# Attention probabilities and layer norm rows transposed by DMA, with feed-forward work begun inside the attention stage

### Which function is being tuned?

```
xn = layernorm(x)
# gated unit with a feature-by-feature attention (needs row sums of softmax(q^T k))
h = silu(norm(xn) @ W_hidden + b);  v, gate = split(h)
qk = silu(norm(xn) @ W_qk + b);     q = qk*gamma0 + beta0;  k = qk*gamma1 + beta1
attn = softmax(q^T k / n)                                # 2048 x 2048
s = (v * sum(attn, -1) * gate) @ W_out + b_out + xn
# two layers of local attention and a gated feed-forward
y = xn
for l in 0, 1:
    hh = shift_token(y);  q, k, v = split(hh @ wqkv[l])  # 8 heads of 64
    q, k = rotary(l2norm(q)), rotary(l2norm(k))
    y = y + local_attention(q, k, v, window 512, one look back) @ wo[l]
    hh = layernorm(shift_token(y)) @ w1[l] + b1[l];  a, g = split(hh)
    y = y + (a * gelu(g)) @ w2[l] + b2[l]
out = x + s * silu(y)
```

### What was edited?

The probabilities of a step are transposed by one DMA from SBUF to SBUF (layout of PT changed to match), in place of TensorE transposes and ScalarE copies; the exponential of step j waits for the DMA of step j-2. The rows of the layer norm are transposed by two DMAs per 128 rows; their normalisation moves to GpSimd for the first 1536 rows, and so do gain and bias for the first 1024. The layer norm of rows 1024 to 1535 moves into the 64 steps. All G and WX units now lie within the steps (WX in halves of eight matmuls). The freed PSUM banks give four pG banks in layer 0, and three score buffers in layer 1. The first 12 units of the feed-forward (W1) stand beside the last output projections. W_out is loaded in halves, the first at the end of the hidden product, before the projections. The order of W1 units changes, and with it when the later weights W1B and W2T are asked for.

```diff
+    order, later = [], {}
+    for t, s in enumerate([29, 32, 35, 38, 44, 46, 49, 51, 54, 56, 59, 61]):
+        for d, what in ((0, "HL"), (2, "LS"), (3, "LN"), (4, "XT")):
+            later.setdefault(s + d, []).append((what, t))
+    later.setdefault(44, []).append(("LE", 0))
+    later.setdefault(57, []).append(("LE", 1))
     for j in range(NJ):
         g, it = divmod(j, 4)
         w, r = divmod(j, 16)
         order.append(("S", j))
+        if l == 0:
+            if j:
+                order.append(("R", j - 1))
         if it == 1 and g >= 1:
             order.append(("PV", g - 1))
+        order += [("G", j) if l == 0 else ("WX", j // 2, j % 2), ("N", j)]
+        if l == 0:
+            order.append(("GS", j))
+        elif j % 2:
+            order.append(("WA", j // 2))
         if w >= 1 and 3 <= r < 11:
             t, half = divmod(r - 3, 2)
+            order.append(("WO", 4 * (w - 1) + t, half))
+        if w >= 1 and 5 <= r < 13 and r % 2:
+            order.append(("XO", 4 * (w - 1) + (r - 5) // 2))
+        order += later.get(j, [])
+    if l == 0:
+        order.append(("R", NJ - 1))
+    order += later[64] + [("W1", 0)] + later[65]
+    order += [("PV", NG - 1), ("W1", 1), ("LE", 2)]
+    for t in range(12, 16):
+        order += [("WO", t, 0), ("WO", t, 1), ("XO", t)]
+    order += [("HL", 12), ("HL", 13), ("W1", 2), ("W1", 3), ("LS", 12), ("LS", 13),
+              ("LN", 12), ("LN", 13), ("W1", 4), ("XT", 12), ("XT", 13), ("HL", 14), ("HL", 15),
+              ("W1", 5), ("LS", 14), ("LS", 15), ("LN", 14), ("LN", 15), ("W1", 6),
+              ("XT", 14), ("XT", 15), ("W1", 7), ("W1", 8), ("LE", 3)]
+    return order + [("W1", i) for i in range(9, W1_EARLY)]
...
-    order = [(m, c) for m in range(3) for c in (0, 1)]
-    order += [(m, 2) for m in range(3)] + [(m, 3) for m in range(3)]
-    return order + [(m, c) for m in range(3, KH) for c in range(4)]
+    order = [(m, c) for m in range(4) for c in range(3)] + [(m, 3) for m in range(4)]
+    return order + [(m, c) for m in range(4, KH) for c in range(4)]
...
-        self.WOUT = at("WOUT", (128, 16, D), BF16, 133 * K)
+        self.WOUT = [at("WOUTA", (128, 16, 512), BF16, 53 * K),
+                     at("WOUTB", (128, 16, 512), BF16, 133 * K)]
...
+        s0, g0 = banks(("pS0", (128, 2, 1024), F32), ("pG0", (128, 4, 512), F32))
+        s1, g1 = banks(("pS1", (128, 3, 1024), F32), ("pG1", (128, 2, 512), F32))
+        self.pS, self.pG = [s0, s1], [g0, g1]
...
+            if what == "N":
+                j = item[1]
+                g, it = divmod(j, 4)
+                G, W = g + zg, band(g // 4, it)[1]
+                if g >= 2:
+                    self.pg_done(e, l, "PV", g - 2)
+                e.wait_ge(self.k["nm"], 2 * (j + zj) + 2)
+                base = (G % 2) * 5120 + it * 1280
+                e.dma_start_transpose(
+                    out=self.PT[:, base:base + 2 * W].rearrange("p (b q) -> p b q", q=128),
+                    in_=self.PB[:, it % 2, 0:2 * W]).then_inc(self.pt_in[4 * (G % 2) + it], 16)
...
+            elif what == "XT":
+                t = item[1]
+                c, s, cols = t // 4, t % 2, slice(t * 128, t * 128 + 128)
+                if c == 2:
+                    self.pg_done(e, l, "WO", 11, 1)
+                    self.pg_done(e, l, "PV", 11)
+                else:
+                    e.wait_ge(self.k["s_full"], 2 * (zj + min(64, 16 * (c + 2))))
+                    self.pg_done(e, l, "WO", 4 * c + 3, 1)
+                e.wait_ge(self.k["lnp" if t < 12 else "lnd"],
+                          12 * l + t + 1 if t < 12 else 4 * l + t - 11)
+                e.dma_start_transpose(out=self.N2[:, 0:4, cols],
+                                      in_=self.NL[l][:, s, 0, 0:512]).then_inc(self.xt_in[s], 16)
+                q = (t % 4) * 128
+                e.dma_start_transpose(out=(self.N2X[l][:, :, q:q + 128] if c == 2 else
+                                           self.N2[:, 4:8, cols]),
+                                      in_=self.NL[l][:, s, 1, 0:512]).then_inc(self.xt_in[s], 16)
...
+    def gain_bias(self, e, l, c):
+        for k in range(8):
+            x = (self.N2X[l][:, k - 4, :] if c == 2 and k >= 4 else
+                 self.N2[:, k, c * 512:(c + 1) * 512])
+            i = e.tensor_scalar(x, x, self.FL[:, l, 0, k:k + 1], self.FL[:, l, 1, k:k + 1],
+                                op0=ALU.mult, op1=ALU.add)
+        return i
+    def normalise_tile(self, e, l, t):
+        s = t % 2
+        e.wait_ge(self.k["lrs"], 2 * (t + NT * l) + 2)
+        return e.tensor_scalar(self.NL[l][:, s, :, 0:512],
+                               self.HF[l][:, s, :].rearrange("p (a b) -> p a b", b=512),
+                               self.MV[:, t, 0:1], self.RS[:, t, 0:1],
+                               op0=ALU.subtract, op1=ALU.mult)
...
-            e.dma_start(out=self.WOUT[:], in_=h["wout"][:]).then_inc(self.k["wout_in"], 16)
+            e.dma_start(out=self.WOUT[1][:], in_=h["wout"][:, :, 512:1024]
+                        ).then_inc(self.wout_in[1], 16)
...
+            elif what == "LN" and item[1] < 12:
+                self.normalise_tile(e, l, item[1]).then_inc(self.k["lnp"], 1)
+            elif what == "LE" and item[1] < 2:
+                self.xt_done(e, l, 4 * item[1] + 2)
+                self.xt_done(e, l, 4 * item[1] + 3)
+                self.gain_bias(e, l, item[1]).then_inc(self.k["lep"], 1)
+            elif what == "PV" and l == 1 and item[1] in (11, 15):
+                self.pg_done(e, 1, *item)
+                for m in ((0,) if item[1] == 11 else (1, 2, 3)):
+                    self.w1_load(e, l, m)
...
-            elif what == "T":
-                j, u = item[1], item[2]
-                w, it = j // 16, j % 4
-                n = 2 * (j + zj) + u
-                jlo, W = band(w, it)
-                e.wait_ge(self.k["nm"], n + 1)
-                if n:
-                    e.wait_ge(self.k["pt"], n)
-                for jj in range(W // 128):
-                    i = e.transpose(self.pPT[:, jj * 128:(jj + 1) * 128],
-                                    self.PB[:, it % 2, u, jj * 128:(jj + 1) * 128],
-                                    self.IDENT[:])
-                i.then_inc(self.k["tp_full"], 1)
             elif what == "PV":
...
+                for it in range(4):
+                    e.wait_ge(self.pt_in[4 * ((g + zg) % 2) + it], 16 * ((g + zg) // 2 + 1))
+                pO = self.pg_slot(e, l, *item)
...
+            elif what == "W1":
+                self.w1_tensor(e, l, item[1])
...
-                        e.wait_ge(self.k["rz"], j + zj - 1)
-                    e.activation(self.PB[:, it % 2, u, 0:W], self.pS[:, u, jlo:jlo + W], AF.Exp,
+                    n = 2 * j + u
+                    e.wait_ge(self.k["mx"], 2 * zj + n + 1)
+                    if u == 0 and j >= 2:
+                        G = (j - 2) // 4 + zg
+                        e.wait_ge(self.pt_in[4 * (G % 2) + (j - 2) % 4], 16 * (G // 2 + 1))
+                    e.activation(self.PB[:, it % 2, u * W:(u + 1) * W],
...
-            elif what == "T":
-                j, u = item[1], item[2]
-                g, it = divmod(j, 4)
-                w = g // 4
-                jlo, W = band(w, it)
-                b0, nb = jlo // 128, W // 128
-                e.wait_ge(self.k["tp_full"], 2 * (j + zj) + u + 1)
-                if g + zg:
-                    e.wait_ge(self.k["o_full"], g + zg)
-                e.activation(self.PT[:, u, b0:b0 + nb, it * 128:(it + 1) * 128],
-                             self.pPT[:, 0:W].rearrange("p (a b) -> p a b", b=128),
-                             AF.Identity).then_inc(self.k["pt"], 1)
             elif what == "PV":
                 g = item[1]
...
+    def w1_tensor(self, e, l, i):
+        (m, c), I, M = W1[i], i + 88 * l, W1[i][0] + KH * l
+        W1B = self.W1B[l]
+        moving = [self.N2X[l][:, k - 4, :] if c == 2 and k >= 4 else
+                  self.N2[:, k, c * 512:(c + 1) * 512] for k in range(DT)]
+        e.wait_ge(self.w1_in[M % 4], 16 * (M // 4 + 1))
+        if m == 0:
+            e.wait_ge(self.k["lep" if c < 2 else "led"], 2 * l + c % 2 + 1)
+        if i == 0:
+            e.wait_ge(self.k["ex"], 2 * NJ * (l + 1))
+        if I >= 2:
+            e.wait_ge(self.k["prod"], I - 1)
+            e.wait_ge(self.k["geb"], I - 1)
+        for k in range(DT):
+            o = e.matmul(self.pa[:, i % 2, :], W1B[:, m % 4, k, 0:128], moving[k],
+                         start=(k == 0), stop=(k == DT - 1))
+        o.then_inc(self.k["pa_full"], 1)
+        for k in range(DT):
+            o = e.matmul(self.pg[:, i % 2, :], W1B[:, m % 4, k, 128:256], moving[k],
+                         start=(k == 0), stop=(k == DT - 1))
+        o.then_inc(self.k["pg_full"], 1)
...
+                for b in range(PG_BANKS[l]):
+                    e.wait_ge(self.pg_free[l][b], PG_END[l][b])
+                e.wait_ge(self.k["led"], 2 * (l + 1))
...
```

(128 more changed lines are left out.)

261 lines of the change are left out of this document (88 added, 173 removed).

### Where does the old version spend its time?

One profiled execution on the slowest core, in us unless ns is written; L12 is line 12 of the kernel. 1 busy time (PEld: TensorE's weight loads), 2 busy tenths in 40 slices (PEclk: granted clock), 3 DMA queues, 4 the chain that ended last, 5 costly groups with the idle time before them and its releaser, 6 DMA issues.

```text
span 2729.3 us, 36139 instructions; the slowest of 8 cores (2718.8 to 2729.3 us)
## 1 busy us (share of the span) xinstructions
PE 2348.2 (86%) x11744; PEld 1074.4 (39%) x11744; DVE 1043.1 (38%) x1937; ACT 950.5 (35%) x1866; POOL 199.5 (7%) x196
## 2 busy tenths in 40 slices
PE   1689999998987599999999999578767758999999
PEld 0333444443433244444444444233333324444444
DVE  3410676665654322222112227444444432122244
ACT  1332665554544221211013337444545523122111
POOL 1110000000000000001311100010000000000121
PEclk9899999998988699999999999788777779999999
DMA  7450130101022153215354410522222253522275
GB/s 173 139 124 1 34 63 1 47 32 70 24 78 65 51 89 67 39 31 137 134 117 79 62 28 16 89 70 82 82 96 66 89 154 63 100 39 39 86 230 178
DMA packets 76656, 216.14 MB, mean 79 GB/s; under 512 B 10791, under 2 KB 21167, under 8 KB 74299
## 3 DMA queue, kind: packets, MB, share of 16 engines
q1 hardware_dynamic: 56876, 145.67, 16.1%
q0 software_dynamic: 19600, 68.17, 15.0%
HBM read 223.19 MB, written 54.59 MB: 102 GB/s over the span
## 4 chain that ended last, share of the span: by engine, by line
PE 78%; DVE 6%; DMA 5%; ACT 5%; issue 5%; SPq 1%; DVEq 0%; ACTq 0%; POOL 0%; POOLq 0%
PE px L1410 11%; PE pa L1392 10%; PE pg L1397 10%; PE pG L1081 9%; PE pG L1102 5%; PE pw L1552 4%; PE pv L1547 4%; PE pqk L604 4%; PE pq L787 4%; PE pPT L1055 3%; PE pS L1037 2%; PE pG L1113 2%; PE pvt L768 2%; PE pO L1070 2%; DMA W1B<-w 2%
## 5 line engine op out<-in xcount | busy, mean ns | idle before, releaser
L1392 PE MATMUL pa<-N,W1B 128*128 128x512 bf16 x1408 | 334.7, 381 | 4.4 <-DMA W1B<-w 2.6
L1397 PE MATMUL pg<-N,W1B 128*128 128x512 bf16 x1408 | 333.1, 379 | 0.0
L1449 DVE SCALAR_TENSOR_TENSOR PROD<-pa,B,GE 128x512 bf16<-128x512 f32 x176 | 132.1, 751 | 486.4 <-ACT GE L1426 486.4
L1410 PE MATMUL px<-W2T,PROD 128*128 128x512 bf16 x1408 | 304.2, 379 | 0.0
L1426 ACT ACTIVATE GE<-pg,B 128x512 bf16<-128x512 f32 x176 | 120.9, 687 | 485.2 <-PE pg L1397 485.2
L1081 PE MATMUL pG<-S 128*128 128x512 bf16 x1024 | 260.7, 413 | 23.6 <-DVE GT L1242 17.4
L1159 ACT ACTIVATE PT<-pPT 128x640 bf16<-128x640 bf16 (+4 forms) x256 | 162.3, 634 | 237.2 <-PE pPT L1055 237.2
L1147 ACT ACTIVATE PB<-pS,AMX 128x640 bf16<-128x640 f32 (+4 forms) x256 | 184.6, 726 | 168.0 <-DVE AMX L1209 156.8
L1392 PEld LDWEIGHTS pa<-N,W1B 128*128 128x128 bf16 x1408 | 138.0, 98 | 172.1 <-issue 8.3
L1055 PE MATMUL pPT<-IDENT,PB 128*128 128x128 bf16 x1120 | 115.4, 234 | 104.7 <-ACT PT L1159 104.2
L1397 PEld LDWEIGHTS pg<-N,W1B 128*128 128x128 bf16 x1408 | 138.0, 98 | 166.8 <-issue 1.3
(11 more groups left out here) (139 smaller groups left out, 2447.6 us busy)
## 6 DMA issues: line engine op xcount, KB each, us to landing
W1B<-w POOLq DMA_DIRECT2D x44, 512.0 KB, 5.5
xa_d<-XR SPq DMA_DIRECT2D x32, 512.0 KB, 2.6
HF<-xa_d SPq DMA_DIRECT2D x64, 256.0 KB, 3.9
X<-xa_d SPq DMA_DIRECT2D x32, 512.0 KB, 4.4
W2T<-w POOLq DMA_DIRECT2D x4, 2816.0 KB, 34.1
XT<-x SPq DMA_DIRECT2D x16, 512.0 KB, 6.1
xn_d<-XN SPq DMA_DIRECT2D x16, 512.0 KB, 3.6
XR<-xn_d SPq DMA_DIRECT2D x16, 512.0 KB, 4.0
```

The costliest lines, as they stand in the source:

```text
L1392: o = e.matmul(self.pa[:, i % 2, :], W1B[:, M % 4, k, 0:128], self.N2[:, k, c * 512:(c + 1) * 512], start=(k == 0), stop=(k == DT - 1))
L1397: o = e.matmul(self.pg[:, i % 2, :], W1B[:, M % 4, k, 128:256], self.N2[:, k, c * 512:(c + 1) * 512], start=(k == 0), stop=(k == DT - 1))
L1410: o = e.matmul(self.px[:, u % 4, :], self.PROD[:, c, k, q:q + 128], self.W2T[:, k, half * 512:(half + 1) * 512], start=(k == 0), stop=(k = ...
```

### How fast was the old version?

| | before |
|---|---|
| time, median of 3 runs | 2733.58 us (2732.11 to 2738.93) |
| profiled execution | 2730.81 us |
| span of its slowest core | 2729.3 us (cores 2718.8 to 2729.3) |
| TensorE busy in the span | 2348.2 us (86%) |
| VectorE / ScalarE / GpSimd busy | 1043.1 / 950.5 / 199.5 us |

### What was predicted before the run?

It bounded the gain by TensorE's idle time in the two attention stages, at most 166 and 243 us; six tenths, 245 us, less 10 us charged for later weights, gave about 2500 us, range 2390 to 2670.

### What happened to the run time?

New time over old: 0.9112, so faster.

The changed kernel takes 2491.55 us (median of 4 runs, 2486.84 to 2496.16) against 2733.11 us before: a ratio of 0.9112, 95% interval 0.909 to 0.9134. The profiled execution took 2490.07 us, its slowest core 2488.5 us.

What follows compares the result with a forecast made beforehand.

Steps and rivals of the forecast that it cites:

- Taking 70 us of transposes from TensorE in each layer: Attention stages: moving transposes off TensorE removes 55 us for probabilities and 15 us for the norm; layer 1 taken the same.
- The norm's 15 us of transposes: Layer norm in the attention stage: its transposes leave TensorE, 15 us of the 70 us removed.
- The bound from TensorE's busy time: Attention stages: TensorE needs some 398 of 564 us and 281 of 491 plus 33: at most 166 and 243 us to win.
- six tenths of the gap to it: Both attention stages: row maxima, normalisation and the in-order DMA queue keep part of the gaps, so 245 us is won.
- Twelve feed-forward units fill the idle end: End of each attention stage: twelve feed-forward units per layer, needed anyway, fill idle time; no separate size given.
- Layer 1 no longer waits 33 us for W_out: Layer 1's attention: the 33 us wait goes, as the first half of W_out is asked for about 100 us earlier.
- The weights W2T are asked for later: 10 us charged: Feed-forward weights: W2T asked for some three units later, W1B behind it already takes 43 us, just hidden; costs 10 us.
- The in-order queue keeps part of the gaps: Attention stages: the in-order DMA queue, with row maxima and normalisation, keeps part of the gaps; no separate size.
- The way to a slower kernel, 15 us for a transpose in each step: 64 attention steps: DMA transposes landing in some 15 us make two steps about 18 us, 576 us per layer; slower 0.17.
- The 2820 us: Whole kernel: time given if slow DMA transposes make the 64 steps 576 us in each layer; slower had chance 0.17.

### Why was the prediction right, and why its reason was not?

The forecast of 2500 us (2390 to 2670, faster) held: 2491.6 us. Its first cause did not.

The main cause of the measured 242 us is the order of the 64 steps, with the PSUM banks that it uses: every step now gives TensorE something to do while the chain of maximum, exponential and normalisation runs, and enough banks that it need not wait for VectorE. With the transposes of the probabilities back on TensorE and the rest as changed, the kernel took 2497.7 us, 6 more than the changed one. With the early feed-forward units and the early half of W_out undone too it took 2576.9 us; then putting back just two old details, two PSUM banks for the q^T k units and W_out units of 16 matmuls in every second step (now half a unit in each step), took it to 2697.3 us. So there these two details carry 120 us, half of the whole. In layer 0 they carry 34 us: TensorE's waits for a bank went from 1.4 to 30 us. In layer 1 they carry 88 us: waits in front of the transposes went from 45.8 to 83.1 us, and the same matmuls kept TensorE busy for 48 us more at a granted clock of 0.77 in place of 0.90.

This price depends on what stands beside the details. Put back alone on the changed kernel they cost about 60 us, 51 to 53 of it in layer 0's steps and 5 to 15 in layer 1's, where the DMA transposes take away the same stall. The new order comes within 6 us of the result without DMA transposes of the probabilities; these, with the two old details, fall 60 us short.

Point by point:

- *Taking 70 us of transposes from TensorE in each layer was the head of the sum.* This step failed. Given the new order, the DMA transposes of the probabilities saved 29 us in layer 0's steps, whose TensorE is full, and lost 14 in layer 1's, where they wait in a queue behind stores. They are not useless in themselves: with the old details, layer 1's steps took 358 us with DMA transposes, against 452 less a wait of 39 for W_out with TensorE transposes, some 55 us. Half units and DMA transposes take away the same stall, so only one of them shows. The prediction never named half units or banks. The norm's 15 us of transposes, the rest of the 70, were put back in no run.
- *The bound from TensorE's busy time, and six tenths of the gap to it.* The size came out (245 expected, less 10; 242 measured), and that is in part luck: no row gave the six tenths, and by layers they would make 100 and 146 us, where 124 and 118 were won (steps and ends together). The bound asked how much idle time there was, not what removes it, so it could hold with the wrong cause. The sum left the clock out: in layer 0's steps the granted clock went from about 0.9 to 0.98, and the same matmuls became cheaper.
- *Twelve feed-forward units fill the idle end.* Right: without them the kernel took 2531 to 2536 us, about 42 more. (The prediction counted five q^T k units of layer 0 after the one at 857 us; there are four.) Early units and early W_out together were worth 79 us when the transposes ran on TensorE (2576.9 less 2497.7).
- *Layer 1 no longer waits 33 us for W_out.* The wait left, but with both halves asked for late again the kernel was only about 13 us slower: the first four DMA transposes, 14.3 to 16.8 us to landing, hold the start of that stage instead (TensorE stood 22.9 us for them there). With TensorE transposes layer 1's steps took 364 us with W_out late and no early units, and 336 with both, 27 us less.
- *The weights W2T are asked for later: 10 us charged.* Mis-sized: TensorE waits 24.8 us for the weights W1B behind them, against 2.6 before, so the term was about 22.
- *The in-order queue keeps part of the gaps.* Right in kind: it waited 78 us for the stores to s_d (halves of the W_out result) in layer 1. Issuing these stores and the reloads behind them from GpSimd gave 15 us; GpSimd then waited 106 us for the same stores.
- *The way to a slower kernel, 15 us for a transpose in each step.* It did not come: a transpose landed in 3.4 us (median over both layers). Only the first two of layer 0 and the first four of layer 1 took 14.3 to 16.8 us. The price it was compared with, 2.6 us for a plain store, was near. The 2820 us given for this way do not follow from its 576 us a layer: that is 247 us above the 461 and 444 us of steps before.

About 34 us separate the kernel with all of these undone (2697.3) from the one before. By the first and last score matmul and the first of the second feed-forward product, they lie in layer 0, in the steps (450 against 461 us) and the end (383 against 412, of which six q^T k units moved into the steps make up some 20, at 3.5 us each); in layer 1 it is 452 against 444 and 388 against 390. How much of it is the layer norm's move to GpSimd and DMA was not separated.

### What carries over to other kernels?

In a step whose chain leaves the matmul engine, cut the independent matmuls so that every step gets an equal piece, and place the piece right where the engine would stand (the place was not tried by itself); an uneven share costs the wait and then the slow clock behind it, here 37 and 48 us of a stage. Before crediting an operation that was moved to another engine, undo it alone with the new order kept: two changes that remove the same stall look like two gains and are one. A queue that issues in order should not mix transfers that a chain waits for with reloads that wait for a store; taking these out was worth 15 us here.

### What did the runs show of the hardware that was not expected?

A DMA transpose from SBUF to SBUF of up to 320 KB (128 partitions of 1280 bf16) landed in 2.3 to 16.5 us, median 3.4, in layer 0's steps, by the answer for PT, the tile that the transposes write (first line: issue time in ns, min/median/max):

```profile
L952 SPq DMA_TRANSPOSE PT<-PB x64: 1168/1337/2156, 385.6 to 777.3; - x64
...
DMA to landing us min/median/max: 2.3/3.4/16.5
```

A store of 512 KB from XR landed in 3.4 us as well (median), and plain transfers of 256 KB in 2.6 to 3.9 us. The Trainium skill ("Advanced Engine Details and Errata", X-Bar Transpose (TRN2)) calls transposes as fast as regular DMAs. The trace agrees in order of size, by the landing times above. Dearer is the issue: 1.34 us of the queue for each transpose, against 0.32 us for the reload of XNB and 0.58 us for its store (medians). And the packets are small: in the whole execution those under 512 bytes went from 10,791 to 193,079.

The late first transposes coincide with weights on the other queue. From 384 to 420 us that queue's packets took 57.1% of the DMA engines' time, and from 1615 to 1655 us 55.9%. Later transposes landed in 2.3 to 7.2 us in both layers. That the weights are the cause was not tried.

```profile
q0 software_dynamic: 720, 3.15, 57.1%
q1 hardware_dynamic: 3257, 1.74, 21.8%
```
